# Shorter hold of the loads, more filler matmuls early, and new engine orders and PSUM banks in a four-layer GNN stack

### What is the reference?

```python
h = jnp.maximum(_layernorm(x, axis=-1), 0.0)
x = x + relu(concat([h, (adj / rowsum(adj)) @ h]) @ weight + bias)      # L0
h = jnp.maximum(_layernorm(x, axis=-1), 0.0)
x = x + L1(h)                                                           # L1: five GRU layers
h = jnp.maximum(_layernorm(x, axis=-1), 0.0)
x = x + softplus(xn @ W_self + (L @ xn) @ W_neigh)                      # L2: normed Laplacian, xn = layernorm(h) * gamma + beta
h = jnp.maximum(_layernorm(x, axis=-1), 0.0)
x = x + relu((h + adj @ h) @ W1 + b1) @ W2 + b2                         # L3
# L1: A = (adj != 0); for each of five layers: m = h @ weight[l]; agg = A^T m; h = gru_cell(agg, h)
```

### What was edited?

The hold in front of the loads is 9 fillers instead of 18. Behind it stand 59 fillers instead of 74, and further fillers come between the first real matmuls: 11 ahead of the first transposes of L0, 4 ahead of its first products, 5 ahead of the second group's transposes. Near the end there are 6 and 14 fillers instead of 10. The loads have a new order (adjT of groups 0 and 1 earlier, adj ahead of adjT of groups 2 and 3, the late weights behind the first turned states), the five engines' lists have new orders, and BANK_OF has new homes throughout. On ScalarE the load of the gate table moves from behind the first rowsT to behind normal0(3). No computation is added or taken away but fillers.

```diff
-BANK_OF = dict(l0_turn="Z H I R".split(),
-               l0_products="Z T Z J".split(),
-               l0_owns="T R H J".split(),
-               l0_sum="I Q H T".split(),
-               message_n="I I T I J I J T J T X I J I X T I T I T".split(),
...
+BANK_OF = dict(l0_turn="H H X R".split(),
+               l0_products="T R Q X".split(),
+               l0_owns="Q T X J".split(),
+               l0_sum="Q Z R T".split(),
+               message_n="R I T I X I T X I J X T X T I I J X T Q".split(),
...
-            load_x(0); pace_loads(); load_fold(); load_hh(); load_x(1); load_l0(); load_columns(); load_x(2); load_adjT(0)
-            load_x(3); load_late(); load_adjT(1); load_adjT(2); load_adjT(3); load_adj(0); load_adj(1); load_adj(2)
-            load_adj(3); turn_high(2); turn_low(2); turn_high(4); turn_low(4); turn_high(5); turn_low(5); turn_high(7)
+            load_x(0); pace_loads(); load_fold(); load_hh(); load_x(1); load_l0(); load_adjT(0); load_columns(); load_x(2)
+            load_adjT(1); load_x(3); load_adj(0); load_adj(1); load_adj(2); load_adjT(2); load_adjT(3); load_adj(3)
+            turn_high(2); turn_low(2); load_late(); turn_high(4); turn_low(4); turn_high(5); turn_low(5); turn_high(7)
...
-            normal0(0); l0_rowsT(0); first_table(); l0_own(0); normal0(1); l0_neigh(0); split_high(0); l0_rowsT(1)
-            normal0(2); l0_own(1); l0_neigh(1); l0_rowsT(2); split_high(1); normal0(3); l0_own(2); normal1(0)
...
+            normal0(0); l0_rowsT(0); l0_own(0); l0_neigh(0); normal0(1); split_high(0); split_high(1); l0_rowsT(1)
+            normal0(2); l0_neigh(1); l0_own(1); l0_rowsT(2); normal0(3); first_table(); l0_neigh(2); l0_own(2); normal1(0)
...
             def start_fillers():
-                warm("T", 18).then_inc(first_fillers, 1)
+                warm("T", 9).then_inc(first_fillers, 1)
...
-            start_fillers(); warm("T", 74); fold(0); fold(1); l0_turn(0); row_of_extremes(); l0_owns(0); spread_peak()
-            l0_products(0); add_rows(0); l0_turn(1); l0_sum(0); l0_owns(1); l0_products(1); l0_turn(2); add_rows(1)
...
-            message_n(19); l2_products(1); mix(0); l2_sum(1); lap_turn(2); lap_turn(3); hide1(0); out_turn(3)
-            warm("Z", 10); l2_turn(2); hide0(0); l2_products(2); project(0); l2_sum(2); l2_turn(3); mix(1); l2_products(3)
...
+            start_fillers(); warm("T", 59); fold(0); warm("T", 11); l0_turn(0); row_of_extremes(); fold(1); warm("T", 4)
+            l0_owns(0); l0_products(0); spread_peak(); add_rows(0); l0_sum(0); warm("Z", 5); l0_turn(1); add_rows(1)
+            l0_products(1); l0_owns(1); l0_turn(2); l0_sum(1); l0_products(2); l0_owns(2); add_rows(2); l0_turn(3)
...
+            l2_turn(1); message_n(19); l2_products(1); warm("J", 6); mix(0); l2_sum(1); hide1(0); hide0(0); warm("J", 14)
+            l2_turn(2); out_turn(3); lap_turn(3); l2_products(2); project(0); l2_sum(2); l2_turn(3); mix(1)
```

More of the change, by code:

```diff
@@ L44 @@
 LAST_PIECE = [max(p for p, group in enumerate(PIECE_GROUP) if group == g) for g in range(NG)]
-BANK_OF = dict(l0_turn="Z H I R".split(),
-               l0_products="Z T Z J".split(),
-               l0_owns="T R H J".split(),
-               l0_sum="I Q H T".split(),
-               message_n="I I T I J I J T J T X I J I X T I T I T".split(),
[L52 to L62, removed]
+BANK_OF = dict(l0_turn="H H X R".split(),
[3 more added lines that the diff above has]
+               message_n="R I T I X I T X I J X T X T I I J X T Q".split(),
+               out_turn="Z T X H".split(),
+               lap_turn="J X I Z".split(),
+               l2_turn="R R X H Z".split(),
+               l2_products="I X J J Z".split(),
+               l2_sum="J T I R Z".split(),
+               mix="Z Q T X X".split(),
+               hide0="I X Q R Z".split(),
+               hide1="R Q R J T".split(),
+               project="X H I T X".split(),
+               fold="J I X Q J".split(),
+               add_rows="X X T Z".split())
 FOLD_PACK = dict(ihT=GATES * P, msgT=LAYERS * P)
@@ L247, in turn_low @@
                 sp.dma_start_transpose(graphs(node_lo[g][:]), state_lo[g][:]).then_inc(lo_turned[g], 16)
-            load_x(0); pace_loads(); load_fold(); load_hh(); load_x(1); load_l0(); load_columns(); load_x(2); load_adjT(0)
-            load_x(3); load_late(); load_adjT(1); load_adjT(2); load_adjT(3); load_adj(0); load_adj(1); load_adj(2)
-            load_adj(3); turn_high(2); turn_low(2); turn_high(4); turn_low(4); turn_high(5); turn_low(5); turn_high(7)
-            turn_low(7); turn_high(8); turn_low(8); turn_high(9); turn_low(9); turn_high(10); turn_low(10); turn_high(11)
-            turn_low(11); turn_high(12); turn_low(12); turn_low(13); turn_high(13); turn_low(14); turn_high(14)
+            load_x(0); pace_loads(); load_fold(); load_hh(); load_x(1); load_l0(); load_adjT(0); load_columns(); load_x(2)
+            load_adjT(1); load_x(3); load_adj(0); load_adj(1); load_adj(2); load_adjT(2); load_adjT(3); load_adj(3)
+            turn_high(2); turn_low(2); load_late(); turn_high(4); turn_low(4); turn_high(5); turn_low(5); turn_high(7)
+            turn_low(7); turn_high(8); turn_low(8); turn_low(9); turn_high(9); turn_high(10); turn_low(10); turn_high(11)
+            turn_low(11); turn_high(12); turn_low(12); turn_high(13); turn_low(13); turn_low(14); turn_high(14)
             turn_high(15); turn_low(15); turn_high(16); turn_low(16); turn_high(17); turn_low(17); turn_high(18)
@@ L333, in node_low @@
                 nc.gpsimd.tensor_tensor(node_lo[g][:], across(rows, GROUPS[g]), node_hi[g][:], ALU.subtract).then_inc(node_ready, 1)
[L335 to L343, removed]
+            identity(); root0(0); root0(1); add_bias(0); root0(2); root0(3); add_bias(1); root1(0); add_bias(2); root1(1)
+            node_low(0); state_low(0); node_low(1); state_low(1); root1(2); keep(0); add_bias(3); state_low(2); keep(1)
+            node_low(2); root1(3); state_low(3); state_low(4); keep(2); state_low(5); node_low(3); root_of_sums(0)
+            keep(3); keep(4); state_low(6); state_low(7); keep(5); state_low(8); state_low(9); add_loops(0); keep(6)
+            root_of_sums(1); state_low(10); keep(7); keep(8); state_low(11); state_low(12); keep(9); root_of_sums(2)
+            root_of_sums(3); keep(10); state_low(13); state_low(14); keep(11); scale_adj(0); scale_adj(1); scale_adj(2)
+            scale_adj(3); state_low(15); keep(12); add_loops(1); keep(13); state_low(16); keep(14); state_low(17)
+            keep(15); root2(0); state_low(18); keep(16); add_loops(2); add_loops(3); keep(17); state_low(19); root2(1)
+            keep(18); root3(0); keep(19); add_b2(0); root2(2); add_b2(1); root3(1); root2(3); root2(4); root3(2)
             add_b2(2); add_b2(3); root3(3); add_b2(4); root3(4)
@@ L603, in finish @@
                   .then_inc(out_done, 1)
[L605 to L623, removed]
+            constants(); statistics0(0); variance0(0); extreme_of_fold(); extreme_of_hh(); statistics0(1); peak_of_row()
@@ new lines, in _ @@
+            bound_of_folds(); variance0(1); peak_of_all(); column_sums(0); scales(); scales_bounded(); scales_inverted()
+            statistics0(2); scales_set(); scales_last(); variance0(2); sum_rows(0); invert_rows(0); gather(0)
+            statistics0(3); variance0(3); sum_rows(1); close0(0); statistics1(0); invert_rows(1); variance1(0); gather(1)
+            close0(1); sum_rows(2); statistics1(1); invert_rows(2); variance1(1); split_low(0); split_low(1); nonzero(0)
+            sum_rows(3); nonzero(1); gather(2); nonzero(2); close0(2); aggregate_low(0); column_sums(1); statistics1(2)
@@ new lines, in _ @@
+            nonzero(3); column_sums(2); variance1(2); reset(0); candidate(0); aggregate_low(1); invert_rows(3)
+            take_new(0); update(0); gather(3); split_low(2); close0(3); split_low(3); split_low(4); statistics1(3)
+            reset(1); variance1(3); candidate(1); aggregate_low(2); take_new(1); update(1); reset(2); candidate(2)
+            aggregate_low(3); take_new(2); update(2); column_sums(3); safe_sums(); reset(3); aggregate_low(4)
+            candidate(3); reset(4); take_new(3); candidate(4); aggregate_low(5); take_new(4); update(3); update(4)
@@ new lines, in _ @@
+            reset(5); candidate(5); aggregate_low(6); take_new(5); update(5); late_weights(); reset(6); candidate(6)
+            aggregate_low(7); aggregate_low(8); take_new(6); update(6); reset(7); split_low(5); candidate(7)
+            aggregate_low(9); reset(8); candidate(8); take_new(7); update(7); take_new(8); update(8); aggregate_low(10)
+            reset(9); candidate(9); take_new(9); update(9); reset(10); aggregate_low(11); candidate(10); scale_mask()
+            factors(); take_new(10); update(10); aggregate_low(12); reset(11); candidate(11); take_new(11); update(11)
@@ L624, in _ @@
+            reset(12); aggregate_low(13); keep_lapT(0); candidate(12); reset(13); aggregate_low(14); take_new(12)
```

(97 more changed lines are left out.)

7 lines of the change are left out of this document (removed).

### What does the profiler show before the change?

One profiled execution on the slowest core, in us unless ns is written; L12 is line 12 of the kernel. 1 busy time (PEld: TensorE's weight loads), 2 busy tenths in 40 slices (PEclk: granted clock), 3 DMA queues, 4 the chain that ended last, 5 costly groups with the idle time before them and its releaser, 6 DMA issues.

```text
span 168.1 us, 3324 instructions; the slowest of 8 cores (165.2 to 168.1 us)
## 1 busy us (share of the span) xinstructions
PE 157.3 (94%) x1101; PEld 108.3 (64%) x1101; DVE 132.0 (79%) x424; ACT 123.5 (73%) x220; POOL 100.0 (60%) x107
## 2 busy tenths in 40 slices
PE   7959999997999999999999999999998999999991
PEld 7939999664444545555554455555663598989991
DVE  1455789998988786887697789998999999968331
ACT  3346689976999877778686859659888987788620
POOL 1208366559585895999963996658624831478200
PEclk9997599999999999999999999999999999999999
DMA  2999600000303303324324205041120000001104
GB/s 66 203 247 354 215 0 0 4 2 0 62 4 62 64 0 62 62 49 81 62 45 84 55 11 108 18 64 31 31 56 8 4 0 6 0 0 62 62 4 125
DMA packets 20592, 9.99 MB, mean 59 GB/s; under 512 B 17888, under 2 KB 18400, under 8 KB 20576
## 3 DMA queue, kind: packets, MB, share of 16 engines
q1 hardware_dynamic: 20576, 9.78, 24.3%
HBM read 4.54 MB, written 1.05 MB: 33 GB/s over the span
## 4 chain that ended last, share of the span: by engine, by line
PE 46%; DVE 15%; ACT 11%; issue 4%; POOL 3%; DVEq 0%
PE ps_Z L879 3%; PE ps_Z L881 3%; PE ps_Z L880 3%; PE ps_R L879 3%; PE ps_R L880 3%; PE ps_R L881 3%; DVE rgate L483 3%; ACT hid L721 2%; ACT rows L646 2%; PE ps_H L879 2%; PE ps_Q L900 2%; PE ps_Q L899 2%; PE ps_H L880 2%; PE ps_H L881 2%; ACT L640 2%
## 5 line engine op out<-in xcount | busy, mean ns | idle before, releaser
L274 POOL TENSOR_TENSOR norm_rstd<-norm_var,minus_half 128x4 f32<-128x4 f32 (+1 forms) x18 | 17.5, 972 | 30.9 <-DVE norm_var L360 21.1
L300 POOL TENSOR_TENSOR state_lo<-state,state_hi 128x512 f16<-128x512 f32 x20 | 23.2, 1161 | 12.7 <-ACT state_hi L694 12.2
L305 POOL TENSOR_TENSOR kept<-zgate,state 128x512 f32<-128x512 f32 x20 | 25.5, 1281 | 4.5 <-ACT zgate L709 4.3
L646 ACT ACTIVATE rows<-x,norm_shift,norm_rstd 128x128 f32<-128x128 f32 x48 | 19.8, 484 | 5.8 <-POOL norm_shift L277 5.7
L483 DVE SCALAR_TENSOR_TENSOR rgate<-ps_H,bhn,rgate 128x512 f32<-128x512 f32 x20 | 14.9, 746 | 5.9 <-ACT rgate L703 5.6
L703 ACT ACTIVATE rgate<-ps_R,brz,gscale 128x512 f32<-128x512 f32 x20 | 15.4, 771 | 4.6 <-PE ps_R L881 4.3
L709 ACT ACTIVATE zgate<-ps_Z,brz,gscale 128x512 f32<-128x512 f32 x20 | 15.5, 776 | 4.0 <-PE ps_Z L881 3.6
L477 DVE TENSOR_TENSOR agg_lo<-ps_Q,agg_hi 128x512 f16<-128x512 f32 x20 | 13.7, 684 | 1.8 <-ACT agg_hi L698 1.8
L350 DVE BATCH_NORM_STATS2 norm_stats<-x 128x6 f32<-128x128 f32 x48 | 10.5, 280 | 4.6 <-DMA x<-x_in 4.5
L694 ACT ACTIVATE state_hi<-state 128x512 f16<-128x512 f32 x16 | 10.1, 628 | 4.5 <-DVE state L502 4.4
L698 ACT ACTIVATE agg_hi<-ps_Q 128x512 f16<-128x512 f32 x20 | 11.9, 594 | 1.6 <-PE ps_Q L900 1.4
(11 more groups left out here) (312 smaller groups left out, 479.6 us busy)
## 6 DMA issues: line engine op xcount, KB each, us to landing
x<-x_in SPq DMA_DIRECT2D x4, 256.0 KB, 7.1
adjT<-adjT_in SPq DMA_DIRECT2D x4, 256.0 KB, 8.1
adj<-adj_in SPq DMA_DIRECT2D x4, 256.0 KB, 8.2
out<-hid SPq DMA_DIRECT2D x3, 256.0 KB, 2.5
fold_pack<-fold_in SPq DMA_DIRECT2D x1, 512.0 KB, 4.4
late_pack<-late_in SPq DMA_DIRECT2D x1, 448.0 KB, 8.0
node_hi<-state_hi SPq DMA_TRANSPOSE x16, 2.4
node_lo<-state_lo SPq DMA_TRANSPOSE x16, 2.5
```

The source lines that it names most:

```text
L274: nc.gpsimd.tensor_tensor(at(n.rstd, part), at(n.var, part), at(minus_half, part), ALU.pow)\
L300: nc.gpsimd.tensor_tensor(state_lo[g][:], state[g][:], state_hi[g][:], ALU.subtract).then_inc(state_ready, 1)
L305: nc.gpsimd.tensor_tensor(kept[g][:], zgate[g][:], state[g][:], ALU.mult).then_inc(kept_done, 1)
L646: last = nc.scalar.activation(of(rows, b), of(x, b), ACT.Relu, bias=n.shift[:, b:b + 1], scale=n.rstd[:, b:b + 1])
```

### How fast was the old version?

| what | before |
|---|---|
| two runs, us | 169.59 and 191.02 (median 180.31) |
| profiled execution, us | 169.86 |
| its span on the slowest core (core 0), us | 168.1 |
| spans of the eight cores, us | 165.2 to 168.1 |
| busy: PE, DVE, ACT, POOL | 94%, 79%, 73%, 60% |
| granted clock of PE, core 0, 10 to 20 us | 0.71 |
| granted clock of PE, core 0, 30 to 160 us | 1.00 |
| DMA share, core 0, 10 to 20 us and 20 to 30 us | 0.93 and 0.00 |
| PE busy, core 0, 70 to 110 us | 40.00 of 40 us |

### What was predicted before the run?

TensorE, almost never idle from the first GRU step, bounds the kernel; mainly the start could move. 169.9 us, less 0.7 (clock), 0.7 (landings) and 0.5 (orders), plus 0.4 (fillers, table load), made 168.4 us, range 166.2 to 170.3.

### Faster or slower?

New time over old: 1.0091, so slower.

The changed kernel takes 172.63 us (median of 27 runs) against 171.46 us for the kernel before (26 runs); the ratio is 1.0091, 95% interval 1.0053 to 1.0129. The prediction was 168.4 us with a range of 166.2 to 170.3 us: the time lies above the range, and the change made the kernel slower where a gain was forecast.

A forecast was written before the change was run, and what follows sets the result against it.

The forecast's parts named there:

- the cost of the later table load: On ScalarE in the prologue: the table load moved to a busier stretch, together with fillers beside real work, costs 0.4 us.
- 0.7 us from earlier landings: Prologue loads: 9 fewer hold fillers release them 0.7 to 0.9 us earlier, L0 weights land some 0.8 us earlier; gain 0.7 us.
- The base of the sum: Whole kernel: the starting time of 169.9 us from which the forecast's gains and costs were counted.
- the clock in the early prologue: TensorE's gap before the L0 products: shorter and with 15 fillers, the clock should hold; worth 0.7 us to the slowest core.
- The allowance of 0.5 us for the new orders: Engine lists and bank homes: a gain of 0.5 us allowed for new orders and homes, which no row prices.
- The way to a longer time: Prologue: earlier loads contend with x of group 0, later table load delays L0 transfers to SBUF and GRU steps; 171.0 us.

### Why was the prediction wrong?

**Main cause.** The change moves ScalarE's load of the gate table, 1.28 us, from a stretch where ScalarE was idle into the chain that ends in the first rows of the second norm. With the other new orders this leaves TensorE idle for 1.5 us at about 25 us on all eight cores, and behind that idle time the granted clock fell, in the trace, on five of the eight: to 0.58 to 0.75 from there to the first GRU gate, where the other three had 1.00. In the trace a core whose clock fell needed up to 6.76 us from there to the first GRU gate, and one that kept it 4.28 us; in 17 of the 18 runs compared the slowest core was one with a mean clock below 0.995. The changed kernel with 24 more fillers in that gap, and the rows as late as ever, took 0.9995 of the time of before (0.995 to 1.004), against 1.0091 (1.0053 to 1.0129) without them: the lower clock is what makes the changed kernel slower than the one before. The two ratios come from separate timings, each against the kernel before beside it. They do not show that the late rows cost nothing, as the new orders give time back elsewhere (below). Where the gap comes from is shown by the table load moved alone in the kernel before, which gave a new wait of 1.2 us on eight cores and a lower clock behind it on six.

**The step that failed most: the cost of the later table load.** The prediction saw that the load went from an idle stretch to a busier one and allowed 0.4 us for it and the fillers together. The wait alone was 1.5 us, of which putting the load back removed 0.8 us, and the clock took 1.0 to 2.5 us more on the five cores of eight where it fell in the trace. With the load put back alone the kernel took 1.0038 of the time of before (0.9997 to 1.0079), which by itself does not tell it from either. The prediction had read the same at 12 us on core 0, where 2.02 us of idle time ahead of the L0 products were followed by a clock of 0.50 from 15 to 20 us, and did not ask whether the change opened a new gap elsewhere. The trace of the changed kernel shows 1.28 us for the load and nothing lost around it: on core 1 it began 0.02 us behind the activation ahead of it, and the next activation 0.01 us behind the load.

**The step that failed next: 0.7 us from earlier landings.** The prediction took 0.7 us off because the loads are released after 9 fillers instead of 18. They were released earlier: the fold weights went out at 2.23 us in place of 3.19 us, 0.96 us for nine fillers. The prediction had the first fillers slower than the mean of 73 ns while the clock was low. On core 0 of the kernel before they began 106 ns apart up to 3.5 us and 55 ns apart from 4.3 to 6.9 us, and the granted clock reads 1.00 in every microsecond of this: the trace has the slower start, but no low clock with it. But their first reader began at 7.6 to 8.4 us, where it began at 7.3 to 8.8 us before, and with 18 fillers in the hold again and the rest as changed at 7.6 to 8.6 us. The L0 weights came no earlier: they landed at 9.6 to 13.2 us against 9.6 to 12.2 us before, and the cores on which TensorE waited for them were four of eight instead of three. The other five cores of the kernel before did not wait for them at all, so an earlier landing had nothing to give there. The term of the sum was -0.7 us and measured nothing. What limits these transfers was not taken apart; the DMA engines of core 0 of the kernel before were busy for 0.93 of the time from 10 to 20 us.

**The base of the sum.** The sum began at 169.9 us, the time of one execution of the kernel before. Over 26 runs that kernel has a median of 171.46 us, so some 1.6 us of the 4.2 us between forecast and measured median are the base and not the change. With this base right the direction would still have been wrong.

**What held in the main: the clock in the early prologue.** The prediction said that with fillers in TensorE's first gap the clock would stay up, and priced this at 0.7 us of the slowest core. In the changed kernel's trace the clock was 1.00 from 10 to 20 us on all eight cores, where core 0 before had 0.71, although four cores still waited 1.6 to 2.1 us for the L0 weights. It is not sure to stay up: with 18 fillers in the hold again it fell there on one core, behind a wait of 2.35 us, in one execution of the kernel with the table load put back on one core, behind 2.03 us, and in the first trace with the later gap filled on one core, behind 2.52 us (0.83, 0.72 and 0.83 from 10 to 20 us). With the later gap filled too, 4% of the cores had a mean clock below 0.995, against 18% before, which fits a return from the early fillers. No run had them alone, so what they are worth in time stays open.

**The allowance of 0.5 us for the new orders.** The prediction took a gain of 0.5 us for the new orders and PSUM homes without a row. In the prologue it had the wrong sign: with the table load back where it was, a wait of 0.7 us was left at the same transposes, because ScalarE then waits 0.35 us for GpSimd's part of the norm (norm_shift) and its rows come after TensorE's work ahead of the transposes has ended. Behind the first GRU gate the orders gave time back. TensorE's waits for turned states rose to 1.0 to 4.2 us a core from 0 to 1.8 us, a mean of 2.65 us against 1.11 us; all other time there fell to a mean of 133.0 us from 135.9 us, of which some 0.5 us is work that moved ahead of the gate. That leaves a gain of about 0.9 us there, an estimate from one execution of each kernel. A gain of this size can make up for the first gate, which begins 0.9 us later in the kernel with the gap filled than before, and these two kernels are level in time.

**The way to a longer time.** The prediction named as the strongest danger that the later table load and contention with x of group 0 delay the start of the GRU steps, and gave 171.0 us for it. The first half came true: in the traces the first GRU gate begins at a mean of 32.1 us in place of 29.6 us. What the prediction left out is the clock that falls behind TensorE's wait. The second half showed as 3.9 to 4.7 us for the first use of x, in place of 3.8 to 4.0 us, and was not what counted.

### What carries over to other kernels?

Where an instruction moves within an engine's list, price it at its new place by who waits there, and not by its own length; then ask what TensorE does in the wait. A gap of 1.5 us on TensorE cost here up to 2.5 us more behind it, so the fillers belong in the gap that the trace of the new kernel shows, and each reordering can make another one. The L0 weights were issued 0.9 us earlier here (3.6 us in place of 4.5 us) and landed no earlier (from 9.6 us on in both): compare landings, not issues.

### What did the runs show of the hardware?

The fall of the clock behind a gap is not fixed. With the same wait of 1.5 us five cores of one execution fell and three did not, with 1.2 us (the table load moved alone) six of eight fell, and behind 0.7 us (the load put back) one of eight in one trace and two of seven in another. In the kernel before cores 0 and 6 both waited 2.02 us for the L0 weights and only core 0 fell (0.71 against 1.00 from 10 to 20 us). So the shortest gap had the fewest falls and did not exclude them, and with eight cores and the slowest one counted, rare is still often. Nor does the length alone decide: in the changed kernel's execution four cores waited 1.6 to 2.1 us at 11 to 13 us and kept the clock, and two of these four fell behind the 1.5 us at 25 us. The table load was followed by the next activation after 0.01 us (23.58 + 1.28 against 24.87 us).
